# Vision tower with eight experts: the second layer of six experts computed with slots along the free axis

## What was changed

For the experts 0 to 5 (and overflow tiles) the second layer holds 64 columns of w2 and streams the 112 slots; the result has features on the partitions. ScalarE takes it out of PSUM with the bias, VectorE transposes it in blocks of 32 x 32 and finishes it in four quarters of 64 columns, and GpSimd scatters each quarter by an indirect DMA of its own. The experts 6 and 7 keep the former second layer. The normalised rows of the experts 2 to 7 are no longer turned by TensorE: ScalarE's queue asks for them in 256-byte pieces, after its gelus of experts 0 and 1, and VectorE transposes the blocks. The residuals of six experts are read as quarters too, with number and score copied to four groups of partitions. The rows of an expert are now asked for between the loads of weights, and the weights lie so in DRAM that a partition's piece is 8 KB (for w1 from expert 2 on). GpSimd has one more clearing at the start.

```diff
+QB = 32
+NQ = P // QB
+CA = CAP // NQ
...
-ROW = 2 * D + 128
+AHEAD = 128
+ROW = AHEAD + 2 * D
 ONCHIP = 2
+TURNED = 6
...
-        hz = sb("hz", [P, NT, ROW])
+        token_rows = sb("token_rows", [P, NT, ROW])
+        hz = token_rows[:, :, AHEAD:ROW]
...
+        def buffer_of(t):
+            r = t % E
+            return rows[:, r, :] if r < RING else more[:, r - RING, :]
 
         def row_of(t):
-            r = t % E
-            return rows[0:CAP, r, :] if r < RING else more[0:CAP, r - RING, :]
+            return buffer_of(t)[0:CAP, :]
+        def turned_out(t):
+            return t < TURNED or t >= E
+        def meta_of(t):
+            return buffer_of(t)[:, 0:2 * NQ].rearrange("p (i m) -> p i m", m=2)
+        def ids_of(t):
+            return buffer_of(t)[:, 2 * NQ:3 * NQ].bitcast(U32)
+        def scatters(t):
+            n = [(NQ if turned_out(u) else 1) for u in range(t % 2, t, 2)]
+            return 16 * sum(n)
+        def blocks_of(t):
+            return buffer_of(t)[:, AHEAD + D:ROW]
...
+        def slots_of(t, k):
+            if t < ONCHIP:
+                return xt[:, t, k, 0:CAP]
+            return xt[:, t % 2, k, :].rearrange("p (i a) -> p i a", i=NQ)[:, :, 0:CA]
...
+        def load_blocks(engine, t, slots):
+            engine.dma_start(blocks_of(t).rearrange("p (i n) -> p i n", i=NQ),
+                             slots[:, AHEAD + D:ROW].rearrange("s (b n) -> b s n", b=NQ)).then_inc(blocks_in[t % E], 16)
...
-                sp.dma_start(w1s[:, r, :, :], w1[t].rearrange("(k p) f -> p k f", p=P)).then_inc(loaded_w1[r], 16)
-                sp.dma_start(w2s[:, r, :, :], w2[t].rearrange("(k p) d -> p k d", p=P)).then_inc(loaded_w2[r], 16)
+                of_chunks = "(k p) f -> p k f" if t < ONCHIP else "(p k) f -> p k f"
+                sp.dma_start(w1s[:, r, :, :], w1[t].rearrange(of_chunks, p=P)).then_inc(loaded_w1[r], 16)
+                sp.dma_start(w2s[:, r, :, :], w2[t] if turned_out(t) else w2_rows[t - TURNED]).then_inc(loaded_w2[r], 16)
...
-            def load_rows(t):
-                sp.dma_start(row_of(t), of_expert[0:CAP, t, :]).then_inc(gathered[t], 16)
+            def load_rows(t, slots):
+                cols = slice(AHEAD - 2, AHEAD + D)
+                if turned_out(t):
+                    sp.dma_start(buffer_of(t)[:, AHEAD:AHEAD + D].rearrange("p (i n) -> p i n", i=NQ),
+                                 slots[:, AHEAD:AHEAD + D].rearrange("s (b n) -> b s n", b=NQ)).then_inc(gathered[t % E], 16)
+                    sp.dma_start(meta_of(t), slots[:, AHEAD - 2:AHEAD].unsqueeze(0).to_broadcast([NQ, P, 2]))\
+                      .then_inc(gathered[t % E], 16)
+                else:
+                    sp.dma_start(row_of(t)[:, cols], slots[0:CAP, cols].rearrange("(a i) n -> i a n", i=NQ))\
+                      .then_inc(gathered[t % E], 16)
 
             sp.wait_ge(q["spread"], 16 * NT)
-            for t in (*range(ONCHIP, RING), *range(ONCHIP), *range(RING, E)):
-                load_rows(t)
-            for t in range(RING, E):
-                load_expert(t)
+            load_rows(0, of_expert[0:P, 0, :])
+            load_expert(RING)
+            load_rows(1, of_expert[0:P, 1, :])
+            load_expert(RING + 1)
+            load_rows(2, of_expert[0:P, 2, :])
+            for t in range(3, E):
+                load_rows(t, of_expert[0:P, t, :])
+                if t + 3 in range(RING + 2, E):
+                    load_expert(t + 3)
...
+            def result_turned(t):
+                act.wait_ge(q["yt_cleared"], 1)
+                act.wait_ge(q["y_ps"], t + 1)
+                if t >= 2:
+                    act.wait_ge(q["yb_ready"], t - 1 if t < E else t - 1 - (E - TURNED))
+                for k in range(KD):
+                    m = nc.scalar.activation(yt[:, t % 2, k, :].rearrange("p (i a) -> p i a", i=NQ)[:, :, 0:CA],
+                                             ps[:, 4 + 2 * (t % 2) + k, 0:CAP].rearrange("p (i a) -> p i a", i=NQ),
+                                             ACT.Identity, bias=tile_of(t)[2][:, k:k + 1])
+                m.then_inc(q["yt_ready"], 1)
+            act.wait_ge(q["loaded_b2c"], 16)
+            gelu(0)
+            gelu(1)
+            act.wait_ge(q["spread"], 16 * NT)
+            for t in range(ONCHIP, 2 * ONCHIP + 2):
+                load_blocks(act, t, of_expert[0:P, t, :])
+            result_turned(0)
+            for t in range(2 * ONCHIP + 2, E):
+                load_blocks(act, t, of_expert[0:P, t, :])
+            for t in range(2, E):
                 gelu(t)
+                if t - 1 < TURNED:
+                    result_turned(t - 1)
...
-            def turn_rows(t):
-                pe.wait_ge(gathered[t % E], 16 * (t // E + 1))
-                if t >= ONCHIP + 2:
-                    pe.wait_ge(q["xt_ready"], t - ONCHIP - 1)
-                for k in range(KD):
-                    for a in range(2):
-                        c = D + k * P + a * ROW_B
-                        m = nc.tensor.matmul(ps[a * ROW_B:(a + 1) * ROW_B, 6 + t % 2, k * CAP:(k + 1) * CAP],
-                                             row_of(t)[:, c:c + ROW_B], ident[0:CAP, 0:CAP], start=True, stop=True)
-                m.then_inc(q["xt_ps"], 1)
...
-                    if t == 1 and f == FT // 2:
-                        turn_rows(2)
                     pe.wait_ge(q["gelu_ready"], FT * t + f + 1)
+                    if turned_out(t):
+                        for k in range(KD):
+                            for a in range(2):
+                                c = k * P + a * ROW_B
+                                m = nc.tensor.matmul(ps[a * ROW_B:(a + 1) * ROW_B, 4 + 2 * (t % 2) + k, 0:CAP],
+                                                     w2s[:, r, f, c:c + ROW_B], gt[:, t % 2, f, :],
+                                                     start=(f == 0), stop=(f == FT - 1))
+                        continue
...
             def rows_turned(t):
-                dve.wait_ge(q["xt_ps"], t - ONCHIP + 1)
+                dve.wait_ge(blocks_in[t % E], 16 if t < E + ONCHIP else 32)
                 dve.wait_ge(q["hidden_ps"], 2 * (t - 1))
-                V.tensor_copy(xt[:, t % 2, :, :],
-                              ps[:, 6 + t % 2, 0:KD * CAP].rearrange("p (k n) -> p k n", k=KD))\
-                    .then_inc(q["xt_ready"], 1)
+                V.transpose(xt[:, t % 2, :, :].rearrange("p k (i a) -> p k i a", i=NQ),
+                            blocks_of(t).rearrange("p (i c k) -> p k i c", i=NQ, c=QB)).then_inc(q["xt_ready"], 1)
+            def result_blocks(t):
+                n = t if t < E else t - (E - TURNED)
+                dve.wait_ge(gathered[t % E], 32 * (t // E + 1) if t % E < TURNED else 16 * (t // E + 1))
+                V.tensor_scalar(ids_of(t), meta_of(t).bitcast(U32)[:, :, 1], float(NQ), C("quarter"), ALU.mult, ALU.add)\
+                    .then_inc(q["id4_ready"], 1)
+                dve.wait_ge(q["yt_ready"], n + 1)
+                if t >= 2:
+                    dve.wait_ge(scattered[t % 2], scatters(t))
+                V.transpose(yb[:, t % 2, :].rearrange("p (i k c) -> p k i c", i=NQ, k=KD),
+                            yt[:, t % 2, :, :].rearrange("p k (i a) -> p k i a", i=NQ)).then_inc(q["yb_ready"], 1)
+                dve.wait_ge(q["yb_ready"], n + 1)
+                for i in range(NQ):
+                    of = slice(i * ROW_B, (i + 1) * ROW_B)
+                    m = V.scalar_tensor_tensor(yout[:, t % 2, of], yb[:, t % 2, of], meta_of(t)[:, i, 0:1],
+                                               buffer_of(t)[:, AHEAD:AHEAD + D][:, of], ALU.mult, ALU.add)
+                m.then_inc(q["y_ready"], 1)
...
             def scatter(t):
                 pool.wait_ge(q["y_ready"], t + 1)
-                pool.indirect_dma_start(out, bass.IndirectOffsetOnAxis(row_of(t).bitcast(U32)[:, 2 * D:2 * D + 1], 0), yout[0:CAP, t % 2, :], None,
+                if turned_out(t):
+                    for i in range(NQ):
+                        pool.indirect_dma_start(out_quarters, bass.IndirectOffsetOnAxis(ids_of(t)[:, i:i + 1], 0),
+                                                yout[:, t % 2, i * ROW_B:(i + 1) * ROW_B], None,
+                                                bounds_check=last_quarter, oob_is_err=False).then_inc(scattered[t % 2], 16)
+                    return
...
-        "w2": a["L0_ffn_w2"],
+        "w2": a["L0_ffn_w2"].reshape(E, FT, P, NQ, KD, QB).transpose(0, 2, 1, 4, 3, 5).reshape(E, P, FT, D),
+        "w2_rows": a["L0_ffn_w2"][TURNED:E].reshape(E - TURNED, FT, P, D).transpose(0, 2, 1, 3),
...
+        "b2_c": a["L0_ffn_b2"].reshape(E, NQ, KD, QB).transpose(1, 3, 0, 2).reshape(P, E, KD),
```

More of the change, by code:

```diff
@@ L167, in vit_tower @@
         b1o = sb("b1o", [P, OVF, FT])
-        b2s = sb("b2s", [P, E, D])
-        b2o = sb("b2o", [P, OVF, D])
+        b2s = sb("b2s", [P, E - TURNED, D])
+        b2c = sb("b2c", [P, E, KD])
+        b2o = sb("b2o", [P, OVF, KD])
```

(76 more changed lines are left out.)

65 lines of the change are left out of this document (25 added, 40 removed).

## The computation

```python
h = patches @ W_proj.T + b_proj + pos_emb          # 36 patches an image, patch width 768
h = concat([cls_tok, h])                            # 16 images x 37 tokens x 256
h = h + attention(layernorm(h))                     # causal, 16 heads of 16
x = layernorm(h)
gates = softmax((x @ w_red) @ normalised(wg).T)     # 8 experts
idx, score = argmax(gates), max(gates)
y = gelu(x @ w1[idx] + b1[idx]) @ w2[idx] + b2[idx] # w1: 8 x 256 x 1024, w2: 8 x 1024 x 256
h = h + y * score
```

## The kernel as it stood

| what | value |
| --- | --- |
| median of three runs | 132.56 us |
| the profiled execution's own time | 132.99 us |
| its span | 131.2 us |
| TensorE matmuls busy | 120.7 us (92%) |
| VectorE, ScalarE, GpSimd busy | 57.1 us, 47.8 us, 43.7 us |
| granted TensorE clock, mean | 0.995 of full speed |
| DMA | 32.77 MB, 19698 packets, 1794 of them under 512 B |
| the chain that ended last | TensorE 81% of the span |

### One profiled run, no edit

How to read it: one execution, slowest core, us unless ns; L and a number is a source line. 1 busy time by engine, 2 the same in 40 slices (tenths; PEclk the granted TensorE clock), 3 DMA queues, 4 the chain that set the end, 5 groups by cost and what they waited for, 6 DMA issues and landing times.

```text
span 131.2 us, 3630 instructions
## 1 busy us (share of the span) xinstructions
PE 120.7 (92%) x1492; PEld 104.5 (80%) x1492; DVE 57.1 (44%) x181; ACT 47.8 (36%) x145; POOL 43.7 (33%) x59
## 2 busy tenths in 40 slices
PE   7849999999999999999998599999999999999970
PEld 2537889877667878797997499998999999999960
DVE  1230699471996858789867000160212121220320
ACT  0300002465675757564545181034415060606000
POOL 8800024580076068435847400022020201102052
PEclk9999999999999999999999999999999999999998
DMA  4999997049629999999999709999999998000011
GB/s 118 336 365 403 385 411 299 13 130 204 139 91 172 145 370 371 372 384 361 391 383 363 288 9 283 299 302 364 396 361 392 310 380 286 22 5 24 2 33 30
DMA packets 19698, 32.77 MB, mean 250 GB/s; under 512 B 1794, under 2 KB 13701, under 8 KB 19678
## 3 DMA queue, kind: packets, MB, share of 16 engines
q1 hardware_dynamic: 18126, 30.06, 70.7%
q0 software_dynamic: 784, 2.12, 4.5%
q10 hardware_dynamic: 768, 0.31, 0.9%
HBM read 27.41 MB, written 5.38 MB: 250 GB/s over the span
## 4 chain that ended last, share of the span: by engine, by line
PE 81%; DVE 5%; DMA 5%; issue 3%; POOL 1%; ACT 1%; SPq 1%; POOLq 0%; DVEq 0%
PE ps L838 20%; PE ps L854 18%; PE ps L548 9%; DMA early<-embed_in 5%; PE ps L695 5%; PE ps L609 4%; PE ps L708 4%; PE ps L739 4%; PE ps L602 4%; PE ps L677 3%; PE ps L702 2%; PE ps L819 2%; PE ps L808 2%; PE ps L635 2%; DVE wide L942 2%
## 5 line engine op out<-in xcount | busy, mean ns | idle before, releaser
L530 ACT ACTIVATE early<-ps,b1s 128x112 f32<-128x112 f32 x64 | 17.1, 362 | 33.4 <-PE ps L838 29.2
L838 PE MATMUL ps<-early,w1s 128*64 128x112 f32 x512 | 27.2, 260 | 2.2 <-issue 2.2
L838 PEld LDWEIGHTS ps<-early,w1s 128*64 128x64 f32 x512 | 26.0, 137 | 3.3 <-issue 3.2
L854 PE MATMUL ps<-w2s,early 128*64 128x256 f32 x224 | 25.9, 379 | 0.0
L854 PEld LDWEIGHTS ps<-w2s,early 128*64 128x64 f32 x224 | 22.0, 130 | 1.2
L548 PE MATMUL ps<-early 128*128 128x256 f32 x60 | 14.7, 392 | 2.3 <-DMA early<-embed_in 2.3
L548 PEld LDWEIGHTS ps<-early 128*128 128x128 f32 x60 | 11.1, 193 | 5.1 <-DMA early<-embed_in 3.8
L1126 DVE COPY early<-ps 128x224 f32<-128x224 f32 x6 | 2.3, 391 | 27.1 <-PE ps L819 27.1
L1271 POOL DMA_INDIRECT out<-pos,early x4 | 3.8, 942 | 27.4 <-DVE pos L1144 27.1
L609 PE MATMUL ps<-xnt,wqkv 128*128 128x296 f32 x32 | 9.1, 422 | 0.0
L1271 POOL DMA_INDIRECT out<-pos,wide x3 | 2.9, 976 | 17.5 <-DVE pos L1144 17.5
(11 more groups left out here) (148 smaller groups left out, 178.5 us busy)
## 6 DMA issues: line engine op xcount, KB each, us to landing
w1s<-w SPq DMA_DIRECT2D x8, 1024.0 KB, 13.2
w2s<-w SPq DMA_DIRECT2D x8, 1024.0 KB, 13.2
early<-embed_in SPq DMA_DIRECT2D x5, 448.0 KB, 8.1
slot_scratch<-nil SPq DMA_DIRECT2D x1, 2240.0 KB, 14.3
early<-slot_scratch SPq DMA_DIRECT2D x4, 280.0 KB, 4.2
wide<-slot_scratch SPq DMA_DIRECT2D x4, 280.0 KB, 6.7
b2s<-b SPq DMA_DIRECT2D x4, 256.0 KB, 7.9
wqkv<-w_qkv SPq DMA_DIRECT2D x1, 768.0 KB, 10.7
```

The source lines that it names most:

```text
L530: nc.scalar.activation(gt[:, t % 2, f, :], ps[:, 2 * (t % 2) + f // 4, (f % 4) * CAP:(f % 4 + 1) * CAP], ACT.Gelu, bias=b1t[:, f:f + 1]).t ...
L838: m = nc.tensor.matmul(ps[a * ROW_B:(a + 1) * ROW_B, 2 * (t % 2) + f // 4, (f % 4) * CAP:(f % 4 + 1) * CAP], w1s[:, r, k, c:c + ROW_B], xt ...
L854: m = nc.tensor.matmul(ps[n0:n1, 4 + t % 2, 0:D], gt[:, t % 2, f, n0:n1], w2s[:, r, f, :], start=(f == 0), stop=(f == FT - 1))
```

## Expected

The prediction took TensorE to bound the changed stage, busy without a pause from 78 us. 132.56 us less 4.7 saved gives 127.9, and 0.4 of waiting makes 128.3 us, range 126.9 to 130.6.

## On the chip

Slower: a run takes 18.8% more time than it did.

The changed kernel takes 157.94 us (median of 10 runs, 156.01 to 159.15), the kernel before 132.57 us (131.48 to 134.63): 1.188 times the time of before (95% interval 1.181 to 1.194), 25.4 us more. The profiled execution took 156.99 us, with a span of 155.1 us.

The account below looks back on a forecast made before the run.

Parts of the forecast that it names:

- TensorE saves 4.7 us: On TensorE, experts' layers: six turnings gone save 2.3 us, six second layers at 3.07 for 3.46 us another 2.3.
- GpSimd's four scatters have room: GpSimd, beside the path: four scatters in place of one, about 4 us a step, fit an expert's step of over 6.
- The reads cost 0.4 us of waiting: Expert 2's turned tile: ready at about 84 to 85 us, TensorE there at 84.2, so 0.4 us of waiting allowed.
- The strongest way to the other side.: Thousands of 256-byte and 8-byte packets delay rows and weights over 0.9 us a step, six steps: about 133.5 us; slower 0.06.

## Review

### Why the prediction was wrong

The prediction was 128.3 us, and the kernel took 157.94 us.

**The main cause.** Two parts of the change, of the same order of size, stop TensorE. One is that GpSimd scatters each result by four indirect DMAs in a row: that alone, put into the kernel before, took it from 133.58 to 150.41 us, and with a single scatter an expert (three quarters of these results then stay unwritten) the changed kernel fell from 157.94 to 145.88 us. The other is the shape of the reads from the scratch, 256-byte and 8-byte pieces in four groups: with whole lines of 1 KB (32 bytes for the numbers) in their place the kernel with a single scatter fell further, from 145.88 to 128.65 us. Without the two the kernel is 4.8 us faster than before, but it then lacks most of six results: this is a bound on what the turned layout can save, not a kernel to use.

**"TensorE saves 4.7 us": right.** The prediction took two terms from the chain of waits: the turning of rows leaves TensorE (six times 0.39 us), and six second layers take 3.07 us each in place of 3.46. In the kernel with a single scatter and reads of whole lines a step of first and second layer took 6.13 us (3.07 each), against 6.91 before with its turning, and the kernel took 128.65 us against 133.49. The transposes on VectorE, the evictions on ScalarE, the 8 KB pieces and ScalarE's asking were all in that run and cost nothing that can be seen.

**"GpSimd's four scatters have room": this step failed.** GpSimd does have room: 5.1 us of work (the prediction said about 4) in a step of over 6. But the prediction priced an engine off the chain by its own time and took it that it touches nobody else. In a run of scatters TensorE goes on at full speed for 2.5 to 4 us, then starts a few matmuls at a time until 0.9 to 1.5 us after the last one, and ScalarE stands with it: in the changed kernel it paused 6.24 us, from 119.4 to 125.7 us, between two gelus whose input was there. In the kernel before with four scatters put in this happened inside the first layer, where no matmul waits for a semaphore, and with its reads and weights untouched: 35 matmuls started in 9.5 us. A single scatter of 0.94 us leaves no mark. That TensorE and ScalarE lack instructions in these stretches is my reading, and it is not shown: the gaps name no releaser, both engines show them at once, and a stock that lasts some 3 us would fit the late start. But the trace has a DMA queue for instructions, and in the changed kernel it moved one piece of 16 KB between 114 and 118 us and none from 117 to 130 us, over the whole of the long crawl. So it shows no fetch that these engines wait for. What the runs show is that the run of scatters brings the crawl; by what way stays open. A sign of it was in the profile before: the gaps from 71.4 to 74.7 us, in the run of five indirect DMAs into the scratch. I had not asked what they were.

**"The reads cost 0.4 us of waiting": this step failed.** The size came from a read of 280 KB that landed in 4.2 us, and the pieces were counted only as a risk. The place that was watched, expert 2's first layer, cost nothing: TensorE began it at 84.38 us without a gap, where 84.2 was foreseen. What had been put at nothing is the time of the engine that asks. In the changed kernel ScalarE's six requests held it from 79 to 99.6 us, its gelus of expert 2 came only then, and TensorE stood 8.66 us before that expert's second layer; the layer behind the stop took 2.2 us more at a granted clock of 0.57. Two lines of the DMA view of the changed kernel, 92.3 to 95.3 us (packets, MB, share of 16 engines), and two of the kernel with a single scatter, 86 to 89 us, while the weights of expert 4 arrive:

```profile
q1 hardware_dynamic: 402, 0.12, 16.3%
q10 hardware_dynamic: 402, 0.10, 15.1%
```

```profile
q1 hardware_dynamic: 167, 1.23, 99.5%
q10 hardware_dynamic: 30, 0.01, 1.2%
```

q1 is SyncE's queue and q10 ScalarE's. When both carry narrow reads they share 268 pieces a microsecond, at a DMA share of about 0.31 and 74 GB/s: the engines are mostly idle. When SyncE's queue carries weights, ScalarE's read gets 10 pieces a microsecond, of the 512 that it needs. Meanwhile requests take long to place, and whoever asks is held: in the changed kernel ScalarE for 10.6 us in two requests, and SyncE 9.27 us in one for 4 KB of numbers.

The Trainium skill ("DMA: Bandwidth & Descriptors", section "Why a DMA increments its semaphore by 16 and not by 1") says that a DMA uses the largest number of engines, up to 16, that divides the slowest dimension of both sides. On the side of the scratch the quarters have a slowest dimension of 4, so it would use 4 of 16. The trace agrees in kind: the share is 0.31 where weights show 0.95 to 1.06. It does not show the number: 0.31 is above 4/16, though shares count packets that overlap on an engine more than once (weights reach over 1.00).

**Who asks was not it.** With a single scatter and SyncE asking in the same narrow pieces the kernel took 148.1 us (144.56 to 149.08), no better than 145.88 (144.31 to 147.85) with ScalarE asking; the wait only moved, to VectorE (12.73 us for the numbers and scores of expert 1). And with the reads spread by four times as many requests, all scatters kept, it took 159.0 us: the stop of 8.66 us was gone and one of 3.43 us had come, but the scatters then fell on a TensorE at work, so that this run does not part the two causes.

**"The strongest way to the other side."** The prediction named small packets that hold up rows at 0.9 us a step, with 133.5 us. The direction was right and the size was not: the reads cost 17.2 us (145.88 - 128.65, with a single scatter), mostly by two stops of together 9.4 us, before the first layer of expert 3 and the second of expert 2, and the low clock behind them, and not by a toll at each step. What the four scatters do to TensorE was not thought of.

**What stays open.** The reads were changed together, and their pieces and their spread over the engines at once, so the shares of the 8-byte pieces, the 256-byte pieces and the slowest dimension are not known apart. Whole lines were not tried with all four scatters kept, so the two causes are known only in this order. Nor was it tried whether the crawl needs indirect DMAs, or comes with any DMAs that GpSimd starts as close together. Nor was it tried whether a whole result can be scattered from the turned layout in one DMA, which the saving would need.

### What to carry to other kernels

An engine off the chain is not free if what is added to it is a run of indirect DMAs: look in the profile before for a run that is already there, and see whether TensorE has gaps with no releaser inside it. Price a DMA by its pieces and its shape, not by its bytes alone, and ask what the queues carry beside it; a request that takes long to place holds the engine that asks, and that engine's other work. Here the turned layout saved its 4.7 us on TensorE only when the results left in as few DMAs as before, so count the DMAs that a new layout needs before you count what it saves.

### What the runs showed of the hardware

Runs of GpSimd's indirect DMAs (0.94 to 0.98 us each, one every 1.25 to 1.28 us) bring TensorE and ScalarE nearly to a stop: with four in a row 1.6 to 2.9 us are lost, with eight in a row 7 to 8 us and the clock besides. Groups of up to six matmuls get through with gaps of 0.3 to 1.1 us between them.

In the kernel with a single scatter, from 86 to 89 us, a queue with 256-byte pieces beside one with 8 KB pieces moved 10 pieces a microsecond, the other 56 over all engines. If the narrow read has 4 engines, as the Trainium skill's rule gives, that is 2.5 on each, and 56 over 16 engines are 3.5: close to turn by turn, one piece each. The Trainium skill ("DMA: Bandwidth & Descriptors", section "Queues, rings and completion order") has an engine drain a packet of typically 9 to 17 descriptors before it turns to another queue. Turns of equal length on both queues would give the same ratio, so the measured 30 pieces against 167 agree with taking turns and do not show how many pieces one turn holds.
